# Weight matrices made inside the first cross-attention, tables set first, small loads on two queues, maxima rows sent by ScalarE

## The edit

The small loads of set-up are issued alternately by SyncE and ScalarE, the mask row first on ScalarE, with a semaphore of its own; VectorE waits for the other small loads after it has split the mask row. `set_tables` on GpSimd runs ahead of the steps of every narrow attention, no longer in step 2. The maxima rows are sent by ScalarE right after it has copied them. The expansion matrix's copy on ScalarE stands behind the gelus of the projection. `weights_phase` is gone: its work is done in the first cross-attention, the transposes in step 16 and the six halves of the rotary matrices in steps 17 to 22, one half in each step, through one PSUM bank.

```diff
@@ -149,7 +149,7 @@
         small_loaded = sem("small_loaded")
         ident_zero, ident_ready, masks_zero, masks_ready = (sem("ident_zero"), sem("ident_ready"),
                                                             sem("masks_zero"), sem("masks_ready"))
-        last_zero = sem("last_zero")
+        last_zero, row_loaded = sem("last_zero"), sem("row_loaded")
         stat_ready, mask_chain, mask_stored = sem("stat_ready"), sem("mask_chain"), sem("mask_stored")
         small = []
         for name in ["L0_attn_Wk", "L0_attn_Wv", "L1_xattn_Wq", "L1_xattn_Wk", "L1_xattn_Wv", "L0_xattn_wq",
@@ -159,7 +159,6 @@
             small.append((v[name][:], a[name]))
         small.append((v["L0_attn_Wf"][:], a["L0_attn_Wf"].rearrange("(j p) d -> p j d", p=P)))
         small.append((v["L1_ffn_sw2"][:], a["L1_ffn_sw2"].rearrange("(j p) d -> p j d", p=P)))
-        small.append((maskrow[:, 0, :], a["mask_Bx1x1xS2_ff0"].rearrange("b o t k -> b (o t k)")))
         small.append((v["exp_bias_row"][:], a["L0_ffn_b_exp"].rearrange("(o d) -> o d", o=1)))
         for name in ["L0_attn_bf", "L1_xattn_bv", "L1_attn_bo", "L0_ffn_b_con", "L0_ffn_down_bias"]:
             small.append((v[name][:], a[name].rearrange("(o d) -> o d", o=1).to_broadcast([P, D])))
@@ -173,12 +172,17 @@
             xt = a["x"].rearrange("b t d -> t b d")
             for i in range(4):
                 sp.dma_start(v["x"][:, 8 * i:8 * i + 8, :], xt[:, 8 * i:8 * i + 8, :]).then_inc(x_loaded[i], 16)
-            for dst, src in small:
+            for dst, src in small[0::2]:
                 sp.dma_start(dst, src).then_inc(small_loaded, 16)
-            sp.wait_ge(small_loaded, 16 * len(small))
             sp.wait_ge(mask_chain, 6)
             sp.dma_start(a["mask_scratch"].rearrange("c b k -> b c k"), maskpart[:]).then_inc(mask_stored, 16)
             sp.wait_ge(mask_stored, 16)
+
+        @block.scalar
+        def _(act):
+            act.dma_start(maskrow[:, 0, :], a["mask_Bx1x1xS2_ff0"].rearrange("b o t k -> b (o t k)")).then_inc(row_loaded, 16)
+            for dst, src in small[1::2]:
+                act.dma_start(dst, src).then_inc(small_loaded, 16)
 
         @block.gpsimd
         def _(pool):
@@ -218,8 +222,7 @@
             for b in range(B):
                 dve.wait_ge(stat_ready, b + 1)
                 dve.bn_aggr(v["moments"][:, b, :], stats[:, b, :]).then_inc(stat_ready, 1)
-            dve.wait_ge(small_loaded, 16 * len(small))
-
+            dve.wait_ge(row_loaded, 16)
             row = maskrow[:]
             dve.tensor_copy(maskpart[:, 0, :], row[:, 0, :]).then_inc(mask_chain, 1)
             dve.wait_ge(mask_chain, 1)
@@ -230,6 +233,7 @@
             dve.tensor_tensor(row[:, 2, :], row[:, 1, :], maskpart[:, 1, :], ALU.subtract).then_inc(mask_chain, 1)
             dve.wait_ge(mask_chain, 4)
             dve.tensor_copy(maskpart[:, 2, :], row[:, 2, :]).then_inc(mask_chain, 2)
+            dve.wait_ge(small_loaded, 16 * len(small))
 
             for name in ["L0_xattn_wq", "L1_xattn_Wq", "L1_xattn_bq"]:
                 dve.tensor_scalar(v[name][:], v[name][:], DH ** -0.5, None, ALU.mult)
@@ -348,7 +352,14 @@
         if masked:
             stage_loaded = {side: several(f"{side}_loaded", WEIGHT_RING) for side in ("up", "down")}
             stage_chain = {side: sem(f"{side}_chain") for side in ("up", "down")}
-            con_loaded, late_loaded = sem("con_loaded"), sem("late_loaded")
+            con_loaded, late_loaded = sem("con_loaded"), several("late_loaded", len(LATE))
+            lateb = bank("lateb")
+            down_turned, up_high, less_done, highs, lows = (sem("down_turned"), sem("up_high"), sem("less_done"),
+                                                            sem("highs"), sem("lows"))
+
+            late_part = lambda t: (LATE[(t - NP - 1) // 2], (t - NP - 1) % 2) if 0 <= t - NP - 1 < 2 * len(LATE) else None
+            of_part = lambda name, low, half: v[name][:, low, 4 * half:4 * half + 4, :].rearrange("p j e -> p (j e)")
+            late_scale = {"wqT": HD1 ** -0.5, "wkT": 1.0, "wvT": 1.0}
 
             operation = lambda t, u: 4 * (t - 2) + (0, 2, 4, 7).index(u)
             load_step = lambda k: 2 + (6 * (k - WEIGHT_RING + 1) + 3) // 4 if k >= WEIGHT_RING else k // 2
@@ -389,11 +400,6 @@
                     sp.dma_start(ks[56:59, r], a["mask_scratch"][:, 2 * n:2 * n + 2, :].rearrange(
                         "c b t -> c (b t)").unsqueeze(1).to_broadcast([3, H, W2])).then_inc(stacked[r], 16)
 
-            def max_rows(n, b):
-                sp.wait_ge(front_emptied, filled(f"max{b}", n))
-                sp.dma_start(qs[MAXROW:MAXROW + 3, n % LANES, :, b * S:(b + 1) * S], mT[:, n % 2, b, :]).then_inc(
-                    m_rows[b][n % 2], 16)
-
             ones = v["ones_bf"][0:3, :].unsqueeze(1).to_broadcast([3, H, W2])
             if cross:
                 for n in range(2):
@@ -416,9 +422,6 @@
                     if has(n - LANES):
                         sp.wait_ge(b_ready, 8 * (n - LANES + 1))
                     stack_queries(n, r)
-                if has(t - 4):
-                    max_rows(t - 4, 1)
-                if has(n):
                     stack_keys(n, r)
                 n = t - 1
                 if has(n):
@@ -440,8 +443,6 @@
                         sp.wait_ge(max_done, MAXES * (n - LANES + 1))
                     sp.dma_start(mask_q[:, n % LANES], a["mask_q"][:, 2 * n:2 * n + 2, :]).then_inc(
                         mask_q_loaded[n % LANES], 16)
-                if has(t - 3):
-                    max_rows(t - 3, 0)
                 if masked:
                     if t == 0:
                         sp.dma_start(v["down_even"][:], a["con_t"]).then_inc(con_loaded, 16)
@@ -452,12 +453,10 @@
                         for side in ("up", "down"):
                             sp.wait_ge(stage_chain[side], STAGE * 9)
                         for i, name in enumerate(LATE):
-                            sp.dma_start(whole_weights(v, i), a[name]).then_inc(late_loaded, 16)
+                            sp.dma_start(whole_weights(v, i), a[name]).then_inc(late_loaded[i], 16)
                             for half in range(2):
                                 sp.dma_start(bias_half(v, i, half), a["L1_attn_b" + name[1]][:, half * 512:(half + 1) * 512]
-                                             ).then_inc(late_loaded, 16)
-            if masked:
-                sp.wait_ge(late_loaded, 16 * 3 * len(LATE))
+                                             ).then_inc(late_loaded[i], 16)
 
         @block.gpsimd
         def _(pool):
@@ -506,6 +505,7 @@
                 pool.affine_select(out=seen, in_=seen, compare_op=ALU.is_ge, fill=0.0, base=0,
                                    pattern=[[0, G], [1, S]], channel_multiplier=-1).then_inc(kept, 1)
 
+            set_tables()
             for t in range(STEPS):
                 for u in range(8):
                     e, j = second(t, u)
@@ -539,8 +539,6 @@
                         pool.tensor_tensor(part_of(2), left, part_of(1), ALU.subtract).then_inc(part3, 1)
                         if t < LANES:
                             clear_keys(t)
-                        if t == 2:
-                            set_tables()
                     n = t - 2
                     if u == 7 and masked and has(n):
                         pool.wait_ge(mask_high, n + 1)
@@ -556,6 +554,9 @@
                 if has(n - 2):
                     act.wait_ge(m_rows[b][n % 2], 16 * (n // 2))
                 act.copy(mT[:, n % 2, b, :], frontb[0:3 * H, 0:S]).then_inc(front_emptied, 1)
+                act.wait_ge(front_emptied, filled(f"max{b}", n))
+                act.dma_start(qs[MAXROW:MAXROW + 3, n % LANES, :, b * S:(b + 1) * S], mT[:, n % 2, b, :]).then_inc(
+                    m_rows[b][n % 2], 16)
 
             def copy_out(n, b):
                 act.wait_ge(pv_done, 8 * n + 4 * b + 4)
@@ -632,6 +633,15 @@
                         act.copy(part[:, t % 2, :, 0, :], qk[:, t % 2]).then_inc(part1, 1)
                     if u == 5 and masked and has(t - 5):
                         copy_onT(t - 5, 0)
+                    if u == 5 and masked and t == NP:
+                        act.wait_ge(stage_chain["up"], STAGE * 9)
+                        act.copy(v["W_up"][:, 0, :], v["up_odd"][:]).then_inc(up_high, 1)
+                        act.wait_ge(down_turned, 1)
+                        act.copy(v["W_down"][:].rearrange("p j d -> p (j d)"), lateb[:]).then_inc(highs, 1)
+                    if u == 5 and masked and late_part(t):
+                        name, half = late_part(t)
+                        act.wait_ge(less_done, t - NP)
+                        act.activation(of_part(name, 0, half), lateb[:], ACT.Copy, scale=late_scale[name]).then_inc(highs, 1)
                     n = t - 2
                     if u == 5 and masked and has(n):
                         act.wait_ge(mask_loaded[n % 2], 16 * (n // 2 + 1))
@@ -736,6 +746,14 @@
```

(31 more changed lines are left out.)

## The computation

```python
# layer 0: causal self-attention, 16 heads of width 8 for queries and keys, 32 for values
o = softmax(Q K^T + causal) V
x = x + (xn + gelu(o) @ Wf + bf)
# layer 0: cross-attention, 16 heads of width 8, a full mask [B, 1, S, S]
x = x + softmax(q k^T / sqrt(8) + mask) v @ wo
# layer 0: feed-forward with nine butterfly stages on either side of a gelu
h = butterfly(xn @ W_exp + b_exp, up_weights)
h = butterfly(gelu(h + up_bias), down_weights)
x = x + (h @ W_con + b_con + down_bias)
# layer 1: rotary self-attention (16 heads of width 64), cross-attention with a key mask, experts (top 2 of 8)
```

## Baseline

| what | value |
|---|---|
| time, median of 3 | 1671.48 us (1668.6 to 1671.78) |
| profiled execution, own time | 1670.64 us |
| its span in the profile | 1668.8 us |
| mean granted TensorE clock | 0.929 of full speed |
| TensorE busy | 1389.1 us (83%) |
| VectorE busy | 1134.3 us (68%) |
| ScalarE busy | 801.5 us (48%) |
| GpSimd busy | 743.3 us (45%) |

### Its profile

The page is one execution under the profiler, slowest core; times in us unless marked ns, Lnnn a source line. Parts: engine busy times, 40 slices in busy tenths (PEclk is TensorE's granted clock), DMA queues, the critical chain, the costliest instruction groups (busy, mean ns, idle before and its releaser), DMA issues. The chain is left out here.

```text
span 1668.8 us, 44228 instructions
## 1 busy us (share of the span) xinstructions
PE 1389.1 (83%) x15744; PEld 1100.1 (66%) x15744; DVE 1134.3 (68%) x4096; ACT 801.5 (48%) x1968; POOL 743.3 (45%) x1085
## 2 busy tenths in 40 slices
PE   0599898847999987977999999999873788866998
PEld 0367666635666663865777777778752566655998
DVE  4576776377888752656878788787626676755777
ACT  1355555534555542433555565555542566643332
POOL 2877774035344310215666666666516544321000
PEclk9999999867999996888999999999975999967999
DMA  4333321035555420010000000000003454300000
GB/s 116 109 88 98 94 83 47 2 120 154 161 153 150 135 74 1 1 38 1 2 2 2 1 2 2 2 2 2 2 1 92 113 143 138 98 1 4 17 16 16
DMA packets 79768, 95.17 MB, mean 57 GB/s; under 512 B 11281, under 2 KB 70993, under 8 KB 74200
## 3 DMA queue, kind: packets, MB, share of 16 engines
q1 hardware_dynamic: 79576, 92.65, 19.3%
HBM read 70.10 MB, written 21.00 MB: 55 GB/s over the span
## 5 line engine op out<-in xcount | busy, mean ns | idle before, releaser
L1244 POOL TENSOR_TENSOR rot_qk<-rot_turns 128x512 f32<-128x512 f32 x128 | 163.8, 1280 | 162.5 <-DVE rot_turns L1365 159.4
L599 ACT ACTIVATE cross_expT<-cross_scoreB 128x512 f32<-128x512 f32 x256 | 152.0, 598 | 128.8 <-PE cross_scoreB L774 126.6
L713 DVE CUSTOM_DVE_ANT_0 self_seen<-self_scoreA,v_causal 128x128 bf16<-128x128 f32 x512 | 113.6, 282 | 74.8 <-PE self_scoreA L774 74.8
L1282 ACT COPY rot_pT<-rot_turn 128x512 f32<-128x512 f32 x128 | 82.1, 642 | 164.7 <-PE rot_out L1443 159.5
L1235 POOL TENSOR_TENSOR rot_probs<-rot_probs,rot_inv 128x512 f32<-128x512 f32 x128 | 133.0, 1041 | 24.4 <-DVE rot_inv L1328 22.2
L713 DVE CUSTOM_DVE_ANT_0 cross_seen<-cross_scoreA,cross_mask_q 128x128 bf16<-128x128 f32 x512 | 117.6, 287 | 38.5 <-PE cross_scoreA L774 38.4
L1262 ACT ACTIVATE rot_probs<-rot_score,rot_negmax 128x128 f32<-128x128 f32 x512 | 142.6, 437 | 0.0
L706 DVE TENSOR_REDUCE cross_negmax<-cross_scoreA 128x4 f32<-128x512 f32 x128 | 87.7, 689 | 62.1 <-PE cross_scoreA L774 59.9
L774 PE MATMUL cross_scoreA<-cross_ks,cross_qs 125*128 125x128 bf16 x1024 | 104.4, 227 | 28.8 <-DMA cross_ks<-mask_scratch 17.5
L1365 DVE TENSOR_TENSOR rot_turns<-rot_proj,v_rope_cos 128x512 f32<-128x512 f32 x128 | 87.8, 686 | 56.6 <-PE rot_proj L976 56.6
L506 POOL TENSOR_SCALAR_AFFINE_SELECT self_expT<-self_expT 128x512 f32<-128x512 f32 x128 | 80.5, 635 | 63.3 <-ACT self_expT L599 63.0
(11 more groups left out here) (306 smaller groups left out, 4059.8 us busy)
## 6 DMA issues: line engine op xcount, KB each, us to landing
stack_scratch<-cross_part SPq DMA_DIRECT2D x32, 384.0 KB, 5.0
cross_qs<-stack_scratch SPq DMA_DIRECT2D x64, 192.0 KB
cross_ks<-stack_scratch SPq DMA_DIRECT2D x64, 192.0 KB
stack_scratch<-self_part SPq DMA_DIRECT2D x16, 384.0 KB
self_qs<-stack_scratch SPq DMA_DIRECT2D x32, 192.0 KB
self_ks<-stack_scratch SPq DMA_DIRECT2D x32, 192.0 KB
v_w_up<-in_L_ffn_up_weights SPq DMA_DIRECT2D x9, 512.0 KB, 4.0
v_w_down<-in_L_ffn_down_weights SPq DMA_DIRECT2D x9, 512.0 KB, 4.9
```

Source lines behind the costliest of these rows:

```text
L599: act.activation(expT[:, j % 4, :], scoreB[j % 2][:], ACT.Exp).then_inc(exp_done, 1)
L713: dve.tensor_tensor_reduce(seen[:, (8 * k + u) % 3, i, :], scoreA[u % 2][:, i * S:(i + 1) * S], hidden, -1.0, 3e38, ALU.add, ALU.min, to[: ...
L1244: pool.tensor_tensor(qk[:, n % 2, u % 2, u // 2], turns[:, i % 2, 0], turns[:, i % 2, 1, ::-1, :], ALU.add).then_inc(rotated, 1)
L1282: act.copy(pT[:, un % 2, :], turnb[:]).then_inc(pT_ready, 1)
```

## A guess before measuring

TensorE bounds the steady stretches, so gains come only where stages start or end: 6 + 7 + 5 + 2 + 6 = 26 us, against 5 us back, giving 1650 us, 8 times in 10 between 1636 and 1664.

## Timing with the edit

The edit saved 0.76% of the run time.

| | before | after |
|---|---|---|
| time, median of 4 | 1671.63 us (1668.6 to 1672.48) | 1659.28 us (1657.38 to 1659.92) |
| ratio, 95% interval | | 0.9924 (0.9911 to 0.9938) |
| profiled execution / its span | 1670.64 / 1668.8 us | 1659.31 / 1657.6 us |

The change took 12.4 us off, 0.8%, where 21 were forecast; the time lies inside the stated range, in its slow half. The page of the changed kernel: busy time, then TensorE and the granted clock in 40 slices.

The account below looks back on a forecast made before the run.

Parts of the forecast that it names:

- Set-up: Start of kernel: two issuing queues, mask row first, bring the last small load at 19 to 20 us; 6 us less.
- Tables cleared first: Starts of attention stages: clearing value tables first on an idle GpSimd removes TensorE's 8.9 us behind the values copy; 7 us.
- Key stacks freed of SyncE's queue: Starts of stages: key stacks queued behind maxima rows on SyncE cost 17.5 us; 5 us taken back.
- 96 transfers on ScalarE with a lower clock: ScalarE issues 96 transfers between its exponentials, and denser TensorE may be granted less clock; 5 us back.
- late exponentials: Each of 96 issues holds ScalarE half a microsecond or more, stalling TensorE; about 50 us, near 1690 us; slower: 0.08.
- Gelu projection: Start of the gelu stage: it starts without the expansion matrix, gaining 2 us of 3.7.
- Matrices: Separate phase of 24.9 us: four of six parts and transposes go into the drain, two stay exposed; 19 us, 6 less.

## Afterwards

### Why the prediction was right on the side and short on the size

The main cause of the missing 9 us is the maxima rows sent by ScalarE. With them sent by SyncE again, and all else as changed, the kernel took 1646.8 us (ratio 0.9853, 0.983 to 0.9876) against 1659.3 (0.9924, 0.9911 to 0.9938); put alone into the kernel before they cost 20 us (1691.1, ratio 1.0126). The main cause of the gain is the move of the weight matrices: alone it gave 1657.1 us (0.9922), and putting the phase back made the changed kernel 15.8 us slower. The parts do not add up exactly; the sends cost 12.5 us beside the rest and 20 alone. The total came near the forecast partly by luck: the matrices brought more than was said, the tables less, and the sends cost more than was counted.

- **Set-up, 6 us forecast.** Right in size: 6.5 us, 28.55 to 22.02. The reason is not quite the one given, that the last small load lands at 19 to 20 us and VectorE still waits for it: no wait for small loads is left. VectorE is held by x, whose four parts arrive later with two queues loading at once (its last statistics end at 16.19 us, 12.36 before), and the mask store ends the stage. The four kernels of the experiments that load by two queues reached the next stage at 22.4 to 22.5 us, the two that load by one at 28.3 and 28.9. The Trainium skill, "DMA: Bandwidth & Descriptors", section "Issuing engines are not separate DMA queues", says that transfers started by several engines run on the same DMA engines and only the time to issue them is saved. By that rule the trace agrees: the loads were issued by 15.0 us and not 20.7, and x came later.
- **Tables cleared first, 7 us forecast.** This step failed, though undoing it in the changed kernel cost 7.2 us (1666.5). TensorE's waits of 8.9 us behind the values copies are gone, but the forecast let the clear run "on an idle GpSimd" for nothing. VectorE's first instruction of the stage went from 0.18 to 2.65 and 3.51 us beside clears of 2.66 and 3.52 us, and the whole layer norm waited: TensorE's waits for the normalised x grew by 2.5 us in each cross-attention. In the second a wait of 4.5 us for the maxima of VectorE came on top. What clearing first is worth without the sends can be read from two kernels in which SyncE sends the rows: the one with everything else changed against the one with the matrices' move alone. The self-attention took 273.7 us against 275.3, the first cross-attention 306.3 against 307.9, the second 226.2 against 224.8: under 2 us in all, by one profile of each. The 7.2 us are dearer because the sends stand beside it: with late tables and ScalarE's sends the self-attention took 283.1 us, and 278.0 with early ones, with a first send of rows that came later, a wait of 3.44 us for them, and a granted clock of 0.73 and not 0.93 in that stretch. How much of the 5 us is wait and how much clock is open. The Trainium skill, "SBUF — State Buffer", section "SBUF: two separate sides", says that VectorE in some modes and GpSimd hold a shared port pair as an exclusive lock for the whole instruction. By that rule the trace agrees, as far as times go: the short instruction started 0.05 us after the clear and ended 0.04 us after it; the mode that it ran in stands in no row.
- **Key stacks freed of SyncE's queue, 5 us gained, and 96 transfers on ScalarE with a lower clock, 5 us lost: nothing in sum.** This is the step that cost most. The waits for key stacks fell by more than was said, by 9.1 us (17.5 to 8.4) in the second cross-attention. But the cost was taken as time on an engine that is half idle, and it is a delay at one place: the issue takes 0.73 to 0.78 us, and together with the wait for the cast ahead of it, the exponential and the copy out that follow stood a microsecond further behind that cast; TensorE's next sums wait for the bank that this copy empties. That wait grew from 8.3 to 27.5 us there and from 7.8 to 18.9 in the self-attention. The second cross-attention lost 8.1 us to the sends in the changed kernel (234.3 against 226.2) and 8.4 in the kernel before (232.8 against 224.4), the self-attention 4.3 (278.0 against 273.7) and 6.4 (281.2 against 274.8). That the place ahead of the copy is the whole of it is not shown: with one send in two moved behind the copy, that wait was 12.6 us shorter, but the wait for the rows 10.5 longer, and the time stayed within its interval (0.9911 against 0.9924). The rows then come too late, or ScalarE has no free place for them; no run tells which. The forecast named late exponentials as the strongest way to slower and gave it 8%, at about 50 us for the 96 issues and a time near 1690. The mechanism came, at 12.5 to 20 us; that the kernel with the sends alone took 1691 us is chance, as that kernel had none of the gains.
- **Gelu projection, 2 us forecast.** Right in kind and larger. From VectorE's last write of the self-attention to the next stage it took 46.4 us before and 41.6 after; ScalarE's gelus start 4.7 us earlier in the stage, as TensorE's two products for the expansion matrix (4.1 us at half the clock before) and the copy were both ahead of them. In the changed kernel with SyncE's sends, where these two products were at half the clock too, it took 42.6 us. No run undoes this part alone. The gain does not show in the time of the two stages together, since the self-attention itself grew from 274.8 to 278.0 us.
- **Matrices, 6 us forecast.** The mechanism held: four halves and the transposes in the drain at the full clock, two exposed at half. Of the terms, the drain grew by 6.0 us (9 forecast), the last two halves with ScalarE and VectorE behind them took 10.8 (9 forecast) and the boundary 1.2 (1 forecast), and the stage gained 8.2 us; with the move alone the drain grew by 7.6 and the last two halves took 9.2. The largest miss is the phase itself, taken as 24.9 us from one profile: with unchanged code it took 28.0 and 28.1 us in the two other kernels that have it, with a granted clock of 0.50 over the last 25 us, against 0.57 in the profile of before. With the phase put back the stage took 12.7 us more. With the move alone the last 25 us ahead of the feed-forward had a clock of 0.83, and in the changed kernel 0.75. By the time of the whole kernel the move alone was worth 14.1 us, 8.3 of them in this stage.
- **Rotary attention, nothing forecast.** It took 516.3 us in the one profile of before and 511.7 to 512.5 in the seven others, the one with the sends alone among them. From the last reciprocal of its sums to its end it was 24.0 us before (1229.1 to 1253.1) and 21.2 after (1210.5 to 1231.7), with the last 30 us at a granted clock of 0.72 and 0.83. This is put down to no part of the change; why it differs was not settled.

### What to carry to other kernels

A transfer issued by a compute engine is priced not by the engine's busy share but by what stands next in its order: here 96 issues of 0.75 us, one in two of them just ahead of an exponential and a copy, cost 12 to 20 us of 1670. Moving one in two of them behind the copy did not win the time back here, as the rows came later; with both tight, the idle engine was the better issuer, in spite of the waits in its queue. A part that is undone in the changed kernel is priced beside all the others: clearing the tables first was worth 7 us next to ScalarE's sends and under 2 us without them. A small phase between two pipelined stages was worth moving into the drain ahead of it: 14 us of 1671, where its own length had promised 6.

### What the runs showed of the hardware

- One ScalarE issue of a transfer of 12 KB took 0.73 to 0.78 us in steady state, and 1.36 and 1.40 us while SyncE issued its own at the same time; one of SyncE for the same rows took 0.77 to 0.79 us, and that of a small load by ScalarE in set-up 0.45 to 0.63 us.
- Beside a clear by GpSimd of 128 x 3072 or 128 x 4096 floats a VectorE instruction on 128 x 32 of them lasted as long as the clear: 0.18 us became 2.65 and 3.51 us.
- Two products of 512 columns took 1.12 us at a granted clock of 1.0 (2.4 GHz) and 2.07 us at 0.5 (1.2 GHz).
- The clock did not follow TensorE's busy share alone: it stood at 0.50 over the phase of the matrices, with TensorE busy 24.8 of 25.1 us there, and at 0.50 over the first 36 us of the first cross-attention, with TensorE busy 15.1 us of them.
